# Value products of a pair's first three key chunks issued one step later

## What was changed

The value products of a pair's first chunk (c = 0) are issued 5 steps behind their scores in place of 4, those of chunks 1 and 2 4 steps behind in place of 3; all others stay at 3. So, counted from a pair's last step e: before, its last values come at e+3, none at e+4, those of the next pair's chunks 0 and 1 at e+5, chunk 2 at e+6, chunk 3 at e+7. After, none come at e+4 and e+5, chunks 0 and 1 at e+6, chunks 2 and 3 at e+7. LAG, which sizes the lists, grows by one.

```diff
-LAG = 4
+LAG = 5
 AVS = [[] for _ in range(NS + LAG)]
 for _s, (_b, _p, _c) in enumerate(STEPS):
-    AVS[_s + (4 if _c == 0 else 3)].append(_s)
+    AVS[_s + (5, 4, 4, 3)[min(_c, 3)]].append(_s)
 for _l in AVS:
     _l.sort()
```

## What the kernel has to compute

```python
x  = layernorm(x)                      # per core: 2048 tokens x 1024, called xn
# attention: 16 heads of 64, one shared key/value head, 2 null keys, causal (first 64 tokens free)
k, v = split(xn @ Wkv);  q = layer_norm(xn) @ Wq
q, k = l2norm(q) * q_scale, l2norm([null_k, k]) * k_scale
attn = softmax(mask(q @ k.T * 8))
a    = (attn @ [null_v, v]) @ Wout
# feed-forward with ternary weights
f    = relu(xn @ quantize(W1).T + b1) @ quantize(W2).T + b2
out  = x + a + f
```

## Baseline

| | before |
|---|---|
| time, median of 3 runs | 892.0 us (890.94 to 892.7) |
| profiled execution, span of its slowest core (core 7) | 890.1 us |
| spans of the 8 cores in it | 879.5 to 890.1 us |
| TensorE matmuls busy | 819.7 us, 92% |
| ScalarE busy | 443.1 us, 50% |
| VectorE busy | 372.6 us, 42% |
| GpSimd busy | 186.0 us, 21% |
| value products (L661), 2176 | 119.7 us busy |
| exponentials (L980), 320 | 305.9 us busy |

### Profiler output for the unedited kernel

One profiled execution on the slowest core, in us unless ns is written; L12 is line 12 of the kernel. 1 busy time (PEld: TensorE's weight loads), 2 busy tenths in 40 slices (PEclk: granted clock), 3 DMA queues, 4 the chain that ended last, 5 costly groups with the idle time before them and its releaser, 6 DMA issues.

```text
span 890.1 us, 17657 instructions; the slowest of 8 cores (879.5 to 890.1 us)
## 1 busy us (share of the span) xinstructions
PE 819.7 (92%) x6208; PEld 408.7 (46%) x6208; DVE 372.6 (42%) x484; ACT 443.1 (50%) x556; POOL 186.0 (21%) x203
## 2 busy tenths in 40 slices
PE   3778888898998899999999999999999999999998
PEld 2444445444544445545444444444444444444443
DVE  5687687886678467567598200000000001000000
ACT  3468789898999789898533002330024300233000
POOL 2565255333336111211100411001110011100100
PEclk9999799998998799999999999999999999999999
DMA  8719899698657988777876321001210012100101
GB/s 264 252 26 233 205 197 301 204 202 235 194 175 172 199 254 239 212 235 221 204 248 204 119 95 48 1 1 48 95 48 1 1 48 95 48 0 1 48 24 48
DMA packets 65443, 121.10 MB, mean 136 GB/s; under 512 B 33616, under 2 KB 34128, under 8 KB 65360
## 3 DMA queue, kind: packets, MB, share of 16 engines
q1 hardware_dynamic: 62256, 112.74, 44.9%
q0 software_dynamic: 2528, 6.88, 3.4%
q10 hardware_dynamic: 576, 0.35, 0.2%
HBM read 100.10 MB, written 14.68 MB: 129 GB/s over the span
## 4 chain that ended last, share of the span: by engine, by line
PE 73%; issue 7%; ACT 7%; DVE 6%; DMA 4%; SPq 2%; POOL 1%; DVEq 0%; ACTq 0%; POOLq 0%
PE ps L694 25%; PE pw L717 12%; PE pav L717 12%; PE ps L641 6%; ACT attnT L980 5%; PE pw L615 5%; PE pav L661 5%; PE pw L588 3%; DMA Wqb<-Wout 2%; DVE bst L793 1%; SPq L1108 1%; DMA xr_sb<-x 1%; PE pw L600 1%; ACT rs L972 1%; PE pw L710 1%
## 5 line engine op out<-in xcount | busy, mean ns | idle before, releaser
L980 ACT ACTIVATE attnT<-ps,negC 128x1024 bf16<-128x1024 f32 (+1 forms) x320 | 305.9, 1011 | 35.6 <-PE ps L641 34.7
L1009 ACT ACTIVATE h_sb<-ps,cfp 128x512 bf16<-128x512 f32 x128 | 87.9, 687 | 301.0 <-PE ps L694 301.0
L694 PE MATMUL ps<-xnT,W1q 128*128 128x512 bf16 x1024 | 221.7, 379 | 0.0
L694 PEld LDWEIGHTS ps<-xnT,W1q 128*128 128x128 fp8e4 x1024 | 100.1, 98 | 120.6
L661 PEld LDWEIGHTS pav<-vones,attnT 128*128 128x128 bf16 x2176 | 103.6, 101 | 79.8 <-issue 38.8
L641 PE MATMUL ps<-QO,khsT 64*128 64x512 bf16 (+3 forms) x640 | 119.5, 367 | 21.5 <-ACT attnT L980 12.9
L1058 POOL TENSOR_TENSOR attnT<-attnT,od_mask 128x256 bf16<-128x256 bf16 x128 | 91.1, 720 | 211.5 <-ACT attnT L980 208.9
L661 PE MATMUL pav<-vones,attnT 128*128 128x65 bf16 x2176 | 119.7, 198 | 13.8 <-DVE o_sb L890 11.4
L911 DVE TENSOR_TENSOR stg<-pav,stg 128x512 f32<-128x512 f32 x16 | 11.0, 691 | 267.7 <-PE pav L717 259.7
L1067 POOL TENSOR_TENSOR stg<-stg,b_sb 128x1024 f32<-128x1024 f32 x16 | 37.4, 2342 | 373.3 <-DMA stg<-ypart 270.0
L717 PE MATMUL pw<-W2q,h_sb 128*128 128x512 fp8e4 x512 | 112.1, 379 | 0.0
(11 more groups left out here) (96 smaller groups left out, 446.2 us busy)
## 6 DMA issues: line engine op xcount, KB each, us to landing
stg<-W1T SPq DMA_DIRECT2D x64, 512.0 KB, 6.3
stg<-W2T SPq DMA_DIRECT2D x64, 512.0 KB, 5.0
y<-stg SPq DMA_DIRECT2D x15, 512.0 KB, 2.9
xw<-x SPq DMA_DIRECT2D x24, 256.0 KB, 6.5
ypart<-xw SPq DMA_DIRECT2D x24, 256.0 KB, 6.1
stg<-ypart SPq DMA_DIRECT2D x12, 512.0 KB, 4.2
xr_sb<-x SPq DMA_DIRECT2D x8, 512.0 KB, 10.9
wq<-Wq SPq DMA_DIRECT2D x8, 512.0 KB, 13.0
```

Source lines behind the costliest of these rows:

```text
L694: mm = pe.matmul(ps[:, k % 4, :], W1q[:, c, fc * 128:(fc + 1) * 128], xnT[:, c, g * BW:(g + 1) * BW], start=(c == 0), stop=(c == ND - 1))
L980: ac.activation(attnT[:, st % 6, :, j0:512], ps[:, 2 * (st % 2):2 * (st % 2) + 2, 0:512 - j0], AF.Exp, bias=negC[:, 0:1]).then_inc(s_exp, 1)
L1009: ac.activation(h_sb[:, fc, :], ps[:, k % 4, :], AF.Relu, bias=b1_sb[:, fc:fc + 1]).then_inc(s_h, 1)
```

## A guess before measuring

In attention TensorE and ScalarE were taken to run almost level, ScalarE binding in most pairs. Of 9 us copy-out wait saved, 3 were kept after 5 us of idle ScalarE and an empty step: 889.0 us, range 884.5 to 893.5.

## Measured

New time over old: 0.997, so close to no change.

The changed kernel took 889.37 us (median of 19 runs) against 891.24 us for the kernel before (median of 19 runs), a ratio of 0.997 with a 95% interval of 0.9955 to 0.9984: 0.3% faster, small but clear of noise. The medians here count every run; ratios, intervals and mean spans leave out the few runs in which the cores of one or both dies show a lower granted clock and a time some per cent longer.

The account below looks back on a forecast made before the run.

Parts of the forecast that it names:

- the extra step: Attention stage: one more step before TensorE reuses the accumulator takes 9 us off its 11.4 us copy-out wait.
- a boundary where the copy-out followed at once: Boundary shown: copy-out ends at 311.91, sixteen products start at 312.21; a step later it would be long done.
- the give-back: Attention boundaries: two double steps in a row idle ScalarE some 0.2 us at each of 24 boundaries, 5 us.
- The size of a double step: Attention stage: eight more products take TensorE about 0.4 us beyond its step.
- the sum: Attention stage: of the 9 us of copy-out wait saved, 3 us are kept after ScalarE's added idle time.
- the gain would reach the end: Tail: the last weight conversion, only 0.5 us ahead of its use by TensorE, moves with the last copy-out.
- The forecast way to the other side: Attention: double steps starve ScalarE 0.4 us at 31 boundaries, 12 us against 9 saved, 895 us; slower had chance 0.20.

Follow-up runs that it names:

- first four experiments: Against the kernel before (891.58 us): weight jobs moved behind copy-out, 0.9959; lags 4, 3, 4, 3, 0.9998; lags 5, 4, 3, 3, 0.9961; change plus moved jobs, 0.9951.

## Looking back

### Why the prediction was right, and where its sum was wrong

The kernel became 0.3% faster (889.37 against 891.24 us), and 889.0 us was forecast.

The main cause is that TensorE no longer stands waiting for VectorE to copy a finished pair out of the one accumulator: this wait fell from 9.9 to 3.4 us (mean of the cores). Two kernels isolate it. With the lags of before and VectorE's weight jobs moved behind the copy-out, the wait fell to 3.6 us and the kernel took 888.34 us, ratio 0.9959 (0.9944 to 0.9973). With the value products joined as often as in the changed kernel, but no more time for the copy-out, the wait stayed at 9.7 us and the ratio was 0.9998 (0.9987 to 1.0009). The mean span of a core says the same of all seven altered kernels: it fell by 2.2 to 4.5 us in the five whose wait fell to 3.7 us or less, and did not fall (885.2 against 885.0, 884.6 against 884.6) in the two where it stayed at 9.7 us or more. New lags on top of the moved jobs brought nothing more (881.2 us with both, 880.5 with the moved jobs alone), as it should be if both act on the same wait.

Below, copy-outs are numbered 1 to 32, and a boundary's time runs from the start of its copy-out to the start of the next.

- That the extra step would take away most of the wait was right. The forecast was 9 of the 11.4 us on the slowest core before (core 7); the same core had 3.8 us left afterwards, so 7.6 went. The term was a little too large, since a step of about 1.06 us doesn't cover waits up to 2.4 us: at the sixteenth copy-out the wait fell from 1.7 to 0.9 us.
- Which waits they were was not seen. The forecast spoke of a boundary where the copy-out followed at once and the wait was 0.56 us; nothing was won there. Most of the gain sits at five boundaries (11, 18, 26, 28, 30): they went from 73.0 to 67.1 us together, while the other 26 rose from 309.4 to 311.3. At four of them VectorE is still on other work, a weight job last, when the accumulator is complete, and the copy-out starts 2.0 us late. But that doesn't mark them alone: at 9, 16 and 17 the copy-out was late as well (by 1.9, 2.5 and 1.7 us), and they took 9.1, 15.4 and 14.1 us before and 9.1, 15.5 and 13.9 after.
- The step that failed is the give-back. The prediction had two double steps in a row starve ScalarE, at 0.2 us a boundary, 5 us in all. ScalarE's wait for scores did not rise, it fell from 32.0 to 27.7 us. One reason is that ScalarE itself had starved behind late copy-outs (1.87 us at the eleventh on core 1), and that went with them: with the weight jobs moved and no product reordered, its wait fell to 24.9 us. Against that kernel the changed one has 2.8 us more, so some starving by the double steps may be hidden in it; it is not shown, and a triple step in place of the two double ones left the wait at 27.4 us. The size of a double step was also set too high: eight more products were to cost 0.4 us, and sixteen hold TensorE for 0.59 us where eight hold it for 0.34, 0.25 us more. What came back came on TensorE, in the empty steps: it waited 3.5 us more for exponentials ahead of scores, and 2.0 us more for projected queries. That the term's size fits (5 us forecast, 5.5 measured) is luck. And the sum kept 3 of the 9 us while it derived only 5 us of give-back; the sixth has no working.
- The clock was left out of the sum. At one boundary, the eleventh, TensorE dropped to 1.2 GHz behind its wait on seven of eight cores, and this cost 1.4 us there; at the sixteenth it dropped on all eight, and this cost nothing that shows. Over the whole kernel it is a small part at most: by the granted clocks of the timed runs a core spends 30.0 us at 1.2 GHz before (standard error 0.4) and 28.6 us after (0.6). At the rate of that boundary, 1.4 us lost for 3.4 us at the lower clock (0.57 of full speed granted over 4 us), the 1.4 us less are worth 0.6 us of the 2.5 us by which the mean span of a core fell, an upper estimate. The kernel with more joining and the old wait had as little time at 1.2 GHz in its attention stage as the changed one (22.2 and 23.3 us, against 30.3) and gained nothing.
- That the gain would reach the end was right: from the last copy-out to the end the kernel took 458.9 us before and 459.4 after, and the last weight conversion stayed just ahead of its use.

The forecast way to the other side, ScalarE starved at every boundary, did not happen. Of 9 us saved 3 were to be kept; of 6.4 us of waits that went, 1.9 us showed in the time. The proportion held, the reasons for it did not.

What stays open: with the new lags in blocks 1 to 3 only, the mean span of a core fell by 2.2 us but the slowest core's by 0.6, and the ratio was 0.9997 (0.9978 to 1.0016). The gain lies in blocks 1 to 3 by the traces, and block 0 alone gave 1.0002, but whether the slowest core's gain needs all blocks or is luck, these runs don't tell. Open too is why the shorter wait at copy-out 16 (1.7 to 0.9 us) gained nothing.

### What to carry to other kernels

When an engine waits for an accumulator to be copied out, look first at what the copying engine does just before. With unrelated jobs ahead of the copy-out TensorE waited about 1.3 us at a boundary here, and moving them behind brought at least as much (ratio 0.9959) as giving the copy-out one more step (0.997), with less given back in other waits. The Trainium skill, in "Perfetto Trace Analysis", "Optimizing Tensor Performance", says that groups of matmuls should rotate through PSUM banks so that one's copy-out overlaps the next one's matmuls; the traces agree: with only one accumulator TensorE waited 9.9 us for its copy-outs. Where no second accumulator is to be had, a schedule that moves the copy-out or the dependent work is a substitute that paid here.

Judge such a step by the boundaries one by one: most of the gain out of 9.9 us of waits came from five of 31 boundaries, a 0.5 us wait elsewhere only changed its name, and one of 1.7 us became half as long without its boundary getting any shorter.

A busy time that falls may be the clock. TensorE's busy time in attention was 2.9 us lower with more joining, and nearly as much lower in a kernel that joined little (330.3 and 330.5 us, against 333.2); both traces had 7 to 8 us less at 1.2 GHz than the trace of the kernel before.

### What the runs showed of the hardware

- Behind a wait of 1.33 us at the eleventh copy-out TensorE's granted clock fell to 1.2 GHz on seven cores and not on the eighth, with the same work. In the kernel with more joining it fell there on three cores of eight, and in the one with new lags in block 0 alone, with the same wait (1.3 to 1.5 us on four cores), on none. So this wait does not by itself decide it. The step took 9.3 to 9.5 us with the fall and 8.0 to 8.2 us without.
- The same fall at the sixteenth copy-out, on all eight cores before and on none after the change, made no difference: 15.4 and 15.5 us.
- Two groups of eight value products (64 columns and a sum each) joined to sixteen hold TensorE for 0.59 us (119.14 to 119.73 in the changed kernel, core 1, from their start to the next matmul's) in place of twice 0.34 us (117.17 to 117.51 in the kernel before, core 1). No gain in the kernel's time came of it while the copy-out was late (ratio 0.9998).
- The slowest of the eight cores lay 4.8 us above their mean in the kernel before (first four experiments, 18 runs) and 6.2 us in the one with the new lags in blocks 1 to 3 (9 runs; the kernel before beside it 4.6), so a gain of 2 us in the mean of the cores can stay hidden in the metric.
